# GpSimd waits for VectorE's normalised rows behind each root of the second norm

## Chip, cores and metric
One core of one Trainium2 chip. The metric is the device time of the kernel in microseconds (us); a smaller one is better.

## The reference
1024 rows of 256 features (4 x 256 tokens) pass through two residual layers.

```
x = x + attn_experts(layernorm(x))   # 4 experts, picked by token id; expert e:
                                     #   g = silu(h @ W[e].T); u = h @ W[e].T; y = (g * u) @ W[e].T
x = x + ffn(layernorm(x))            # shared expert + top-2 of 8 experts:
    base_y = silu_mul(h @ base_gate_up) @ base_down          # 256 -> 2 x 512 -> 256
    probs = softmax(h @ gate_w);  w, idx = top_k(probs, 2);  w = w / w.sum()
    out = sum over the two of  w * (silu_mul(h @ expert_gate_up[e]) @ expert_down[e])
```

The layer norms have no weights: (x - mean) / sqrt(var + 1e-5). All is float32.

## The kernel before, in words
The rows are cut into 8 tiles of 128 rows (NT = 8). Each float32 matrix operand is split in two parts, a high part (a copy in the type fp32r) and a low part (the value minus the high part); a product is three matmul passes over these parts (`product`, L879 to L889). The high parts are made by ScalarE (`high`, L441), the low parts of activations by VectorE (`low`, L568), and those of weights by GpSimd (`low_part`, L354 to L358: one subtraction of 128 x 1024 elements between SBUF tiles).

**First pass** (up to about 100 us). Tile by tile, TensorE does `step(i)` (L957): the up product of tile i, the ranks of tile i-3, the turn (transposes) of the next tile, the turn of the second norm's rows of tile i-2 (`norm_turn`), the down product of tile i-1, the gate's logits of tile i-2, and the turn of tile i's hidden rows. VectorE does its `step(i)` (L696): low part of the hidden rows (`a_low`), the normalised rows of the second norm (`norm2`, L628), the gated products (L637), two more low parts, the slots of the rows (`slot_rows`, with "seen" at L620), the first norm of tile i+2 (`norm1`, L593) and `add_and_choose` (L655): the residual add (L661), variance (L680, semaphore r_var), the choice of two experts, the one-hot sum "both" (L692) and a copy of the one-hots (L693). norm2 of a tile stands one step behind its variance in VectorE's queue.

GpSimd's part of the first pass is the loop at L380: for each tile the root of the variance (`root`, L375: a power of -0.5 over 128 x 1, semaphore r_rstd), then the low part of the weights' chunk or chunks that fall due (`low_parts`, one chunk a turn, two in the turn i = 1 and two at L388), then the two row stores of tile i-3 (`scatter`, L360: indirect DMAs of normalised rows to their places in DRAM). Behind the loop stand the last root, the stores of tiles 5 to 7, low parts, and three pads (stores of zeros behind the rows of an expert).

The chunks of weights go round a ring of 4 raw slots: SyncE loads chunk h when the low part of chunk h-4 is made (L251), ScalarE makes the high part, GpSimd the low part. Of the shared expert and the first five of the eight experts the weights are split this way; GpSimd loads and splits the other three later.

**Second part.** Five tiles of the shared expert, then 23 routed tiles in a table that VectorE works out (L773 to L804; t_row at L796), then three more shared tiles, and the mixing of the routed rows. The first routed tile's load waits for all row stores, all pads and the table (L292 to L296).

The semaphore r_xn counts VectorE's norm2 (L628); TensorE's norm_turn and ScalarE's keep wait on it before the change.

Of the kernel before, what the change touches and what calls it, by code (L numbers as in the profile page):

```python
# [20 lines left out]
def xattn_moe_ffn(nc, x, token_ids, ctx_w, gate_w, base_gate_up, base_down, expert_gate_up, expert_down, out):  # L21
# [39 lines left out]
    with ExitStack() as ctx:  # L61
# [6 lines left out]
        def sem(name):  # L68
            return ctx.enter_context(nc.semaphore(name))
# [120 lines left out]
        r_bn, r_mv, r_var, r_rstd, r_xn = sem("r_bn"), sem("r_mv"), sem("r_var"), sem("r_rstd"), sem("r_xn")  # L190
# [137 lines left out]
        def _(pool):  # L328
# [42 lines left out]
            def low_parts(i):  # L371
                for h in range(FIRST_CH[i], FIRST_CH[i] + STEP_CH[i]):
                    low_part(h)

            def root(i):  # L375
                pool.wait_ge(r_var, i + 1)
                g.tensor_tensor(rstd2[:, :], veps2[:, :], neg_half[:, 0:1], ALU.pow).then_inc(r_rstd, 1)

            low_parts(0)
            for i in range(1, NT):  # L380
                root(i - 1)
                low_parts(i)
                if i >= 3:
                    scatter(i - 3)
            root(NT - 1)
            scatter(NT - 3)
            scatter(NT - 2)
# [715 lines left out]
```

## Time and profile before

| | us |
|---|---|
| runs of the kernel before | 275.14, 275.57, 278.47 (median 275.57) |
| the profiled execution, its own time | 276.77 |
| its span, first to last instruction | 275.1 |
| mean granted TensorE clock in it | 0.944 |
| TensorE busy | 231.0 (84%) |
| VectorE busy | 155.5 (57%) |
| ScalarE busy | 106.0 (39%) |
| GpSimd busy | 132.7 (48%) |

The rows that follow come from that one execution. In them PE is TensorE's matmul, PEld its weight load, DVE VectorE, ACT ScalarE, POOL GpSimd and SP SyncE. Positions are microseconds from the span's start. The text in brackets at the end of a timeline row is how long the engine stood idle in front of it, and what ended that.

### The profile page before, as it was taken

The page shows a single profiled execution, that of the slowest core. Times are in us where ns is not written, and L with a number is a line of the kernel's source. Part 1 is how long each engine was busy: PE and PEld are TensorE (multiplying, and loading weights), DVE is VectorE, ACT ScalarE, POOL GpSimd, SP SyncE. Part 2 cuts the span into 40 slices and gives each one's busy share as a digit, 9 for nine tenths or more (in the row PEclk, how much of TensorE's full clock was granted, in tenths as well). Part 3 has the DMA queues.
Part 4 walks back from the last instruction along what each step waited for, and adds up shares of the span by engine and source line. Part 5 has one row for each costly group of instructions (what it writes and reads, how often), then busy time and mean ns, then how long its engine had stood idle before and what let it go on. Part 6 is the DMA issues. An engine that isn't in the chain of part 4 may idle for free.

```text
span 275.1 us, 5166 instructions
## 1 busy us (share of the span) xinstructions
PE 231.0 (84%) x1380; PEld 203.1 (74%) x1381; DVE 155.5 (57%) x401; ACT 106.0 (39%) x190; POOL 132.7 (48%) x106
## 2 busy tenths in 40 slices
PE   0559897797797498781995999999999999999993
PEld 0548787596587486671884889888898988889892
DVE  1396987969986944889441234343333433333676
ACT  2375543334343215350461333434344343433420
POOL 2139750615633626676060049989996000047720
PEclk9997997989997987996898899999999999999999
DMA  6744752031234037470055113435311111135551
GB/s 194 287 150 152 200 185 95 19 117 65 88 114 136 32 82 251 132 238 13 22 175 188 41 57 115 145 121 145 122 49 65 38 57 57 57 95 159 164 156 57
DMA packets 21484, 31.89 MB, mean 116 GB/s; under 512 B 2688, under 2 KB 17408, under 8 KB 21472
## 3 DMA queue, kind: packets, MB, share of 16 engines
q1 hardware_dynamic: 18496, 22.43, 25.7%
q0 software_dynamic: 2976, 9.31, 10.4%
q8 instruction: 6, 0.10, 0.1%
q14 instruction: 6, 0.05, 0.1%
HBM read 22.43 MB, written 9.31 MB: 115 GB/s over the span
## 4 chain that ended last, share of the span: by engine, by line
PE 70%; DVE 13%; DMA 8%; issue 5%; ACT 2%; SPq 1%; DVEq 0%
PE ps_up L887 32%; PE ps_dn L887 25%; PE ps_at L876 7%; DMA x_in<-rows_in 4%; DMA raw<-in_ctx_dram 3%; DVE t_row L796 3%; PE ps_xT L876 2%; DVE aT_lo L568 2%; DMA raw<-in_L_ffn_base_down_dram 1%; DVE xn L628 1%; PE ps_x L876 1%; DVE both L692 1%; DVE xres L841 1%; ACT hid L477 1%; PE ps_up L899 1%
## 5 line engine op out<-in xcount | busy, mean ns | idle before, releaser
L357 POOL TENSOR_TENSOR w_lo<-raw,w_hi 128x1024 fp32r<-128x1024 f32 x27 | 64.1, 2388 | 9.6 <-ACT w_hi L441 8.9
L887 PE MATMUL ps_up<-w_lo,xT_hi 128*128 (+1 forms) x156 | 53.6, 426 | 2.0 <-DVE w_lo L568 2.0
L568 DVE TENSOR_TENSOR aT_lo<-ps_at,aT_hi 128x512 fp32r<-128x512 f32 (+1 forms) x39 | 31.1, 797 | 42.6 <-ACT aT_hi L441 42.3
L887 PE MATMUL ps_up<-w_hi,xT_lo 128*128 (+1 forms) x156 | 49.8, 401 | 0.0
L887 PE MATMUL ps_up<-w_hi,xT_hi 128*128 (+1 forms) x156 | 49.0, 396 | 0.0
L736 DVE TENSOR_TENSOR hid<-hid,ps_up 128x512 f32<-128x512 f32 x31 | 21.3, 687 | 40.1 <-PE ps_up L887 38.9
L441 ACT ACTIVATE aT_hi<-ps_at 128x512 fp32r<-128x512 f32 (+1 forms) x39 | 26.7, 685 | 38.1 <-PE ps_at L876 38.1
L887 PE MATMUL ps_dn<-w_hi,aT_lo 128*128 128x256 f32 (+1 forms) x188 | 32.6, 309 | 7.0 <-DVE aT_lo L568 7.0
L887 PEld LDWEIGHTS ps_up<-w_hi,xT_lo 128*128 128x128 f32 x156 | 30.2, 193 | 6.8
L887 PEld LDWEIGHTS ps_up<-w_hi,xT_hi 128*128 128x128 f32 x156 | 29.9, 192 | 6.9
L887 PE MATMUL ps_dn<-w_lo,aT_hi 128*128 128x256 f32 (+1 forms) x188 | 34.2, 315 | 0.7 <-ACT aT_hi L441 0.7
L887 PEld LDWEIGHTS ps_dn<-w_hi,aT_lo 128*128 128x128 f32 x188 | 28.7, 217 | 7.4 <-DVE aT_lo L568 7.4
L430 POOL DMA_INDIRECT raw<-rows_done,back x16 | 15.5, 968 | 37.2 <-DMA rows_done<-y_out 32.6
L887 PEld LDWEIGHTS ps_up<-w_lo,xT_hi 128*128 128x128 f32 x156 | 27.3, 197 | 6.1 <-issue 2.6
L414 POOL TENSOR_TENSOR w_hi<-raw,zeros 128x1024 fp32r<-128x1024 f32 x9 | 21.7, 2407 | 20.4 <-PE ps_dn L887 20.1
L887 PE MATMUL ps_dn<-w_hi,aT_hi 128*128 128x256 f32 (+1 forms) x188 | 30.8, 296 | 0.0
L876 PE MATMUL ps_at<-ident,hid 128*128 128x128 f32 x188 | 29.1, 288 | 1.9 <-DVE hid L637 1.9
L441 ACT ACTIVATE xT_hi<-ps_xT 128x256 fp32r<-128x256 f32 x39 | 14.9, 383 | 36.5 <-PE ps_xT L876 36.5
L519 ACT ACTIVATE hid<-ps_up 128x512 f32<-128x512 f32 x31 | 18.5, 598 | 26.4 <-PE ps_up L887 26.3
L887 PEld LDWEIGHTS ps_dn<-w_lo,aT_hi 128*128 128x128 f32 x188 | 26.9, 204 | 1.1 <-ACT aT_hi L441 0.9
L887 PEld LDWEIGHTS ps_dn<-w_hi,aT_hi 128*128 128x128 f32 x188 | 27.5, 208 | 0.0
L876 PEld LDWEIGHTS ps_at<-ident,hid 128*128 128x128 f32 x188 | 22.5, 147 | 2.1 <-DVE hid L637 2.1
(118 smaller groups left out, 253.4 us busy)
## 6 DMA issues: line engine op xcount, KB each, us to landing
raw<-_ffn_expert_gate_up_dram SPq DMA_DIRECT2D x10, 512.0 KB, 3.8
x_in<-rows_in SPq DMA_DIRECT2D x31, 128.0 KB, 2.1
raw<-_ffn_expert_gate_up_dram POOLq DMA_DIRECT2D x6, 512.0 KB, 3.8
rows_done<-y_out SPq DMA_DIRECT2D x23, 128.0 KB
raw<-n_L_ffn_expert_down_dram SPq DMA_DIRECT2D x5, 512.0 KB, 3.8
raw<-n_L_ffn_expert_down_dram POOLq DMA_DIRECT2D x3, 512.0 KB, 4.5
raw<-in_ctx_dram SPq DMA_DIRECT2D x1, 1024.0 KB, 7.4
raw<-_L_ffn_base_gate_up_dram SPq DMA_DIRECT2D x2, 512.0 KB, 8.3
```

Of the source, the lines that this page charges most:

```text
L357: g.tensor_tensor(w_lo[:, w:w + CH], raw[:, (h % RAW) * CH:(h % RAW + 1) * CH], w_hi[:, w:w + CH], ALU.subtract).then_inc(w_los, 1)
L414: g.tensor_tensor(w_hi[:, w:w + CH].rearrange("p (f d) -> p f d", d=D), raw[:, (h % RAW) * CH:(h % RAW + 1) * CH].rearrange("p (f d) -> p ...
L430: g.indirect_dma_start(out=got[:, TOPK * i + k, :], out_offset=None, in_=ys[0:RT_TILES * P, :], in_offset=bass.IndirectOffsetOnAxis(ap=bac ...
L441: a.activation(out, src, ACT.Copy).then_inc(done, 1)
L477: a.activation(hid[:, c], ps_up[:, c], ACT.Silu).then_inc(a_silu, 1)
L519: a.activation(hid[:, 0:I], ps_up[:, 0:I], ACT.Silu).then_inc(f_silu, 1)
L568: v.tensor_tensor(out, src, hi, ALU.subtract).then_inc(done, 1)
L628: v.tensor_scalar(xn2[:, :], xres[:, ds(i, 1), :].rearrange("p a d -> p (a d)"), mv2[:, 0:1], rstd2[:, 0:1], ALU.subtract, ALU.mult).then_ ...
L736: v.tensor_tensor(hid[:, 0:I], hid[:, 0:I], ps_up[:, I:GU], ALU.mult).then_inc(f_act, 1)
L796: chain(v.tensor_tensor(t_row[:, :], t_row[:, :], t_start[:, :], ALU.subtract))
L876: last = nc.tensor.transpose(dst[:, k * P:(k + 1) * P], src[:, k * P:(k + 1) * P], ident[:, :])
L887: last = m(dst, lhs(k)[a], rhs(k)[b], start=(n == 0 and k == 0), stop=(n == len(parts) - 1 and k == ks - 1))
```

## The change
In `root`, behind the power that makes the root of tile i, GpSimd waits until VectorE has made the normalised rows of tile i. What follows in GpSimd's queue (low parts of weights, row stores, the next root) comes behind this wait. `root` is called eight times.

```diff
             def root(i):
                 pool.wait_ge(r_var, i + 1)
                 g.tensor_tensor(rstd2[:, :], veps2[:, :], neg_half[:, 0:1], ALU.pow).then_inc(r_rstd, 1)
+                pool.wait_ge(r_xn, i + 1)
 
             low_parts(0)
             for i in range(1, NT):
```

## Rows read from the trace of the kernel before

**Rows 1.** The page: TensorE's busy tenths and granted clock, 40 slices.

```profile
PE   0559897797797498781995999999999999999993
...
PEclk9997997989997987996898899999999999999999
```

**Rows 2.** Stretches: length; PE, PEld, DVE, ACT, POOL busy; clock; DMA; GB/s.

```profile
31.70:39.08 7.38, 6.17 (x47) 5.65 (x46) 6.35 (x21) 3.23 (x6) 4.58 (x3) 1.00 0.88 273
38.08:49.04 10.96, 9.17 (x57) 8.24 (x56) 8.80 (x29) 4.14 (x7) 2.93 (x2) 0.84 0.22 74
49.04:60.15 11.11, 9.40 (x57) 8.32 (x56) 8.93 (x30) 4.24 (x7) 5.06 (x4) 0.85 0.25 84
60.15:69.75 9.60, 7.68 (x57) 6.76 (x56) 8.90 (x30) 4.13 (x7) 4.92 (x4) 1.00 0.24 83
69.75:79.43 9.68, 7.95 (x58) 6.84 (x56) 8.67 (x30) 4.24 (x7) 4.91 (x4) 1.00 0.32 107
79.43:90.80 11.37, 9.15 (x55) 8.12 (x53) 8.38 (x29) 3.97 (x7) 4.92 (x4) 0.85 0.31 93
90.80:99.20 8.40, 4.79 (x29) 4.79 (x30) 5.63 (x18) 1.29 (x2) 4.87 (x4) 0.80 0.10 35
```

**Rows 3.** Waits: who waited for whom: us in total, times, longest.

```profile
PE ps_x L876 <- DVE xn L628: 9.0, 7, 2.1
...
PE ps_rt L946 <- DVE both L692: 7.8, 5, 3.8
```

**Rows 4.** Timeline of one step, 59 to 69 us: start, duration, engine, line.

```profile
59.25 0.42 DVE L661 TENSOR_TENSOR xres<-ps_dn,xres 128x256 f32 x1 [1.76 <-PE ps_dn L887]
...
60.93 0.56 POOL L377 TENSOR_TENSOR rstd<-veps,neg_half 128x1 f32<-128x1 f32 x1 [5.57 <-DVE veps L680]
...
61.47 2.38 POOL L357 TENSOR_TENSOR w_lo<-raw,w_hi 128x1024 fp32r<-128x1024 f32 x1
61.55 2.33 DVE L693 COPY hot_all<-hot 128x16 f32 x1
...
64.94 0.40 DVE L628 TENSOR_SCALAR xn<-xres,mv,rstd 128x256 f32 x1
...
65.39 0.44 PE L876 MATMUL ps_x<-ident,xn 128*128 128x128 f32 x2 [1.92 <-DVE xn L628]
...
67.66 0.15 DVE L620 TENSOR_TENSOR seen<-seen,both 128x8 bf16<-128x8 bf16 x1
...
68.86 0.42 DVE L661 TENSOR_TENSOR xres<-ps_dn,xres 128x256 f32 x1 [0.27 <-PE ps_dn L887]
```

**Rows 5.** Timeline: a row store of GpSimd beside VectorE's copy.

```profile
102.63 1.04 POOL L365 DMA_INDIRECT rows_in<-xn_all,slots  x1 [0.20 <-issue]
...
103.34 0.29 DVE L693 COPY hot_all<-hot 128x16 f32<-128x16 f32 x1
```

**Rows 6.** Timeline of the first second norm, 31 to 36 us.

```profile
31.14 4.79 POOL L357 TENSOR_TENSOR w_lo<-raw,w_hi 128x1024 fp32r<-128x1024 f32 x2
...
31.76 1.91 DVE L628 TENSOR_SCALAR xn<-xres,mv,rstd 128x256 f32<-128x256 f32 x1
...
33.59 1.65 DVE L637 SCALAR_TENSOR_TENSOR hid<-hid,mask,ps_up 128x256 f32<-128x256 f32 x4
```

**Rows 7.** Timeline at the end of the first pass, 91 to 95 us.

```profile
94.41 0.18 PE L946 MATMUL ps_rt<-seen,ones 128*128 128x8 bf16 x1 [3.76 <-DVE both L692]
```

**Rows 8.** Timeline: the same pass of eight matmuls in two steps.

```profile
44.70 1.91 PE L887 MATMUL ps_dn<-w_hi,aT_lo 128*128 128x256 f32 x8
...
66.62 1.12 PE L887 MATMUL ps_dn<-w_hi,aT_lo 128*128 128x256 f32 x8
```

**Rows 9.** Timeline of the routing table, 121 to 130 us.

```profile
121.00 7.40 DVE L796 TENSOR_TENSOR t_row<-t_row,t_start 1x23 f32<-1x23 f32 x1
...
121.39 6.97 POOL L357 TENSOR_TENSOR w_lo<-raw,w_hi 128x1024 fp32r<-128x1024 f32 x3
...
129.74 1.22 PE L887 MATMUL ps_dn<-w_hi,aT_lo 128*128 128x256 f32 x4 [6.66 <-DVE aT_lo L568]
```

## The prediction, made before the change was run

> **What bounds the kernel now.** I read the page first. TensorE is busy 84% of the span, but its clock row and its busy row both dip in the first third [rows 1]. So the next view is the table by stretches, cut where TensorE begins the up product of a tile [rows 2]. Each of these stretches is one step of the first pass (attention experts, second norm, gate), with the same work in it. They last 9.6 to 11.4 us, and in none of them is TensorE busy throughout; in three the granted clock is 0.84 or 0.85 as a mean, in two it is 1.00. From about 150 us to the end the page shows TensorE full at full clock [rows 1]; nothing there depends on how GpSimd orders the first pass.
>
> The view of waits names who keeps TensorE waiting in the first pass: VectorE's normalised rows (9.0 us over 7 turns) and VectorE's one-hot sum "both" (7.8 us over 5) [rows 3]. The timeline of one step shows why VectorE is late [rows 4]. VectorE adds ps_dn at 59.25, makes the variance, GpSimd makes the root at 60.93 and at once starts a low part of 2.38 us (61.47). VectorE's copy of 16 elements a row, L693, starts at 61.55 and takes 2.33 us: it ends when the low part ends. The same copy takes 0.29 us at 103.34, where only a row store of GpSimd runs beside it [rows 5]. So a short VectorE operation between SBUF tiles is held for the rest of GpSimd's low part. Queued behind it are aT_lo (L568) and the normalised rows (L628, 64.94), and TensorE, whose up product is long done, idles 1.92 us before the turn at 65.39. The pattern is there in all 7 steps of the pass: the victim is L693 or L692 ("both") in six of them, and in the first step L628 itself (31.76, 1.91 us against 0.40) [rows 4, 6, 7].
>
> **The change part by part.** It adds eight waits on GpSimd, one behind each root. Nothing is removed, and no instruction changes. Queued behind the wait of tile i-1 are the low part or parts of loop turn i, the two row stores of tile i-3, and the next root. Behind the eighth wait stand the row stores of tiles 5 and 6, two low parts, the stores of tile 7 and three pads; the first routed tile's load waits for all stores and pads.
>
> *Where the low part lands.* It now starts behind L628, not behind the root. Behind L628 VectorE runs the gated products, xT_lo and x2_lo, each with one operand in PSUM. That such operations run beside a low part is shown at 33.59: four gated products in 1.65 us inside GpSimd's two low parts that run from 31.14 to 35.93 [rows 6]. The first operation between SBUF tiles is "seen" (L620) at 67.66, 2.3 us behind the end of L628 (64.94 + 0.40 = 65.34) [rows 4]. The low part would then last from 0.1 to 2.5 us behind that end, so it catches L620 by 0.2 us. I count 0.2 us of VectorE time per step as its cost.
>
> *VectorE's cycle.* From the add at 59.25 to the add at 68.86 is 9.61 us. Take off 2.33 - 0.15 = 2.18 us of the held copy (0.15 is what L620, of a like size and not held, takes) and 0.27 us in which it waited for TensorE: 7.2 us of its own [rows 4]. With 0.2 for L620 and up to 0.2 for row stores that now fall beside its small operations (L693's 0.29 there against some 0.15 [rows 5]) it is 7.4 to 7.6 us.
>
> *TensorE's cycle.* The step 60.15 to 69.75 is 9.60 us at clock 1.00 with 1.92 us idle: 7.7 us of work. The step 69.75 to 79.43 has 7.95 us of busy time in 9.68 [rows 2, 4]. So 7.7 to 7.95, and TensorE becomes the bound of the step, ahead of VectorE by 0.1 to 0.5 us. I take 7.9 us, if the clock stays at its upper level.
>
> *GpSimd's cycle.* Behind L628: low part until 2.5, two row stores until about 5.2 (1.04 us each [rows 5], and some 0.5 us for the gaps, an estimate), and the next variance comes 1.7 us behind the add (60.93 against 59.25), that is about 5.2 us behind L628. The root takes 0.56, so it is there 2.3 us behind the add, and its reader L628 comes no sooner than 3.5 us behind it (64.94 - 2.18 - 59.25). GpSimd has over 1 us to spare before its lateness reaches VectorE. Bounds for what the eight waits cost by themselves: 0 if that slack holds, and if it did not hold by one row store, 1 us per step, 7 us in all. I take 0.
>
> The sum against the profiled execution (276.77 us, span 275.1):
> - First step, 31.70 to 38.08: L628 no longer loses 1.5 us; TensorE's idle share of the window is 7.38 - 6.17 = 1.2 us, which goes. But this loop turn has two low parts, 4.8 us together. They will run from 32.3 to 37.1 (L628 ends at 31.76 + 0.40) and hold the next norm of the first kind (L593), which VectorE reaches 2.4 us behind L628, about 34.6. Now the add comes 3.4 us behind L628's end at 33.67, at 37.1; with TensorE 1.2 us sooner it could begin at 35.9, and it begins at 37.2: 1.3 us late, of which 0.5 us is VectorE's slack per step. So -1.2 + 0.8. If VectorE gets in between the two low parts, the 0.8 is 0.
> - Four steps, 38.08 to 79.43: 41.35 us become 4 x 7.9 = 31.6: -9.75.
> - The step 79.43 to 90.80: 11.37 becomes 7.9: -3.45.
> - 90.80 to 99.20: here TensorE stands 3.76 us until "both" is there [rows 7]; "both" is held by the low part as L693 was, so some 2.2 us of that go. 1.5 us of standing is left, and then two transposes and a down product, 3.4 us at full clock (65.39 to 68.86 [rows 4]): 5.0 in place of 8.4, -3.4.
> - Behind 99.2: 0. The eighth wait holds the stores of tile 5 until L628 of tile 7, by at most the distance from a root to L628's end in the step shown (61.49 to 65.34, 3.9 us). But the stores of tile 6 wait for slots that VectorE makes behind that same L628 (L751 ahead of L754), so the queue could go no further than one tile's stores anyway: bounds 0 and 3.9, and I take 0. Low parts, pads and expert loads keep their distance from the routing table. All of it just comes earlier.
>
> Sum -17.0 us: 276.77 - 17.0 = 259.8. The profiled execution was 1.2 us above the median of the runs shown (275.57), so against the median **258.6 us**.
>
> One rule of the Trainium skill is weighed here. The trace shows one VectorE subtraction of 23 elements, L796, that starts at 121.00 and takes 7.40 us while GpSimd runs three low parts back to back (6.97 us from 121.39); TensorE then stands 6.66 us [rows 9]. *SBUF — State Buffer*, section "SBUF: two separate sides", says that VectorE (in a two-port mode, or with two SBUF inputs) and GpSimd share one pair of ports as an exclusive lock held for the whole instruction, and the other blocks. By that rule a victim waits for one low part, 2.4 us, and the trace agrees at L693 (2.33) but not at L796 (7.40). By the rule alone this wait would be some 5 us shorter, and the sum would give 253.6 us; by the row it stays.
>
> **The rivals.**
> 1. *The clock does not recover.* TensorE's passes of 8 matmuls take 1.91 us at the low level and 1.12 at the high one [rows 8]. Steps at 0.84 or 0.85 last 33.44 us for three where the two at 1.00 would make 28.92: 4.5 us. In 90.80 to 99.20 it is another 1.2. If TensorE drops just as often, 5.7 us of my 17 are not there: 264.3. For it: the step 60.15 had 1.92 us of idle and no drop, so idle time alone doesn't decide. Against: TensorE has hardly any idle time left, and where it has none, from 150 us on, the clock is full.
> 2. *The stall moves.* If the low part catches L620, L622 or L593 for most of its length, VectorE's cycle is 7.2 + 2.2 = 9.4 in place of 7.9. Over six steps 9 us are given back: 267.6, with the clock loss 273. It happens if GpSimd starts the low part more than 1 us behind L628; one engine follows another here within 0.1 us (TensorE's turn at 65.39 behind L628's end at 65.34), which speaks against it.
> 3. *The routing table escapes.* If L796 meets only one low part behind the changed timing, TensorE's wait of 6.66 shrinks by about 5 us: 253.6. For it: in the first pass every victim got in behind one low part, even with a second queued. Against: that stretch keeps its order.
> 4. *Slower: the clock stays at half through the whole pass.* Place: the seven steps. Price: 7.7 us of work at 1.91 / 1.12 is 13.1 us per step, against 10.6 as the mean of the six now; six times 2.5 is +15, so 290. It decides from a mean granted clock under about 0.75 in the pass. For it: four of the seven stretches already have drops. Against: every drop shown follows standing time.
> 5. *It does nothing*: if low parts rarely meet victims. The rows speak against it, 7 of 7.
>
> **How the numbers follow.** Forecast 0.55, clock 0.16, stall moves 0.11, table escapes 0.12, slower 0.03, nothing 0.03. The range runs from the table's case to the milder moved stall: 253 to 268; it leaves out some 0.15. A measurement of this kernel can tell about 2%, so 5.5 us, from no change: faster is under 270.1. Faster: forecast, clock, table and half of the moved stall, 0.89; same: 0.08; slower 0.03.
>
> **What would show it.** Right: L693, L692 and L628 at 0.2 to 0.4 us in every step; low parts starting 0.1 us behind L628; steps of 7.7 to 8.1 us with the granted clock at 1.00; L620 or L593 held by less than 0.5 us except once near 34.5; the routed tiles 17 us earlier and otherwise unchanged. Wrong: L620, L622 or L593 above 1 us in most steps; root (L377) starting more than 0.3 us behind its variance; TensorE waiting for L628 in the loop; a clock under 0.9 between 38 and 85 us; a different length of L796; or a stretch behind the pass that grew.

## The result, and the profile after

The changed kernel takes 257.38 us (median of 10 runs, 254.93 to 258.23), the one before 275.64 (10 runs, 273.35 to 278.47). The ratio is 0.934, with a 95% interval of 0.930 to 0.937: 18.3 us faster. 258.6 was forecast, with a range of 253 to 268.

The profiled execution of the changed kernel is at the fast end of its runs: 254.92 us, span 253.3, against 276.77 and 275.1 before. The spans are 21.8 us apart, the medians 18.3; so the list of where it went, at the end of this section, adds up to more than the result. An execution more than 1.5% above the fastest of its kernel counts as slow and stays out of the ratios and intervals; here that is one of the four runs of experiment 6 (254.5 us) and up to two of the seven of the kernel before beside experiments 5 to 12. Behind the added line, line numbers are one higher than before (L628 is L629, L692 is L693, L693 is L694, L620 is L621, L593 is L594).

The page, TensorE's busy and clock rows:

```profile
PE   0578999999979769179879999999999999999993
...
PEclk9979999999999999959999999999999999999999
```

Against [rows 1] the clock has no dip in the slices of the pass (5 to 12) any more; two are left, in slice 3, ahead of it, and in slice 18, behind it. TensorE's busy row still has a 7 in slice 12, where the last step stands. The stretches, cut where TensorE begins an up product, as in [rows 2] (only the first row starts elsewhere than the first row there), with the same columns:

```profile
28.33:35.51 7.18, 7.04 (x52) 6.33 (x50) 6.03 (x17) 3.80 (x7) 4.89 (x3) 1.00 0.73 233
35.51:42.98 7.47, 7.47 (x58) 6.78 (x56) 6.71 (x29) 4.02 (x7) 3.44 (x3) 1.00 0.45 147
42.98:50.75 7.77, 7.70 (x58) 6.76 (x56) 6.88 (x30) 4.10 (x7) 4.40 (x4) 1.00 0.25 80
50.75:58.51 7.76, 7.69 (x58) 6.76 (x56) 6.89 (x30) 4.09 (x7) 5.16 (x5) 1.00 0.36 126
58.51:66.08 7.57, 7.57 (x58) 6.77 (x56) 6.54 (x30) 4.02 (x7) 4.98 (x5) 1.00 0.38 127
66.08:73.60 7.52, 7.52 (x55) 6.60 (x53) 6.40 (x29) 3.75 (x6) 5.19 (x5) 1.00 0.40 117
73.60:78.36 4.76, 3.23 (x29) 3.23 (x29) 4.35 (x18) 1.41 (x2) 2.56 (x3) 1.00 0.28 103
```

In the five full steps (35.51 to 73.60) length and TensorE's busy time are the same figure or 0.07 apart, and the clock is 1.00 in every row: TensorE bounds these steps. In the last row it still stands 1.5 us. VectorE's busy time per step fell from 8.4 to 8.9 us to 6.4 to 6.9, by 2.0 to 2.1: that is the held time. The waits of [rows 3], 9.0 us for the normalised rows and 7.8 for the one-hot sum, are now:

```profile
PE ps_x L877 <- DVE xn L629: 0.2, 1, 0.2
...
PE ps_rt L947 <- DVE both L693: 4.1, 3, 1.9
```

The timeline of one step, to be laid beside [rows 4]:

```profile
49.85 0.42 DVE L662 TENSOR_TENSOR xres<-ps_dn,xres 128x256 f32 x1 [0.27 <-PE ps_dn L888]
...
51.53 0.56 POOL L377 TENSOR_TENSOR rstd<-veps,neg_half 128x1 f32<-128x1 f32 x1
...
52.15 0.17 DVE L694 COPY hot_all<-hot 128x16 f32 x1
...
53.69 0.40 DVE L629 TENSOR_SCALAR xn<-xres,mv,rstd 128x256 f32 x1
...
54.15 0.44 PE L877 MATMUL ps_x<-ident,xn 128*128 128x128 f32 x2
...
54.17 2.41 POOL L357 TENSOR_TENSOR w_lo<-raw,w_hi 128x1024 fp32r<-128x1024 f32 x1 [2.08 <-DVE xn L629]
...
56.40 0.20 DVE L621 TENSOR_TENSOR seen<-seen,both 128x8 bf16<-128x8 bf16 x1
...
57.61 0.42 DVE L662 TENSOR_TENSOR xres<-ps_dn,xres 128x256 f32 x1 [0.27 <-PE ps_dn L888]
```

GpSimd stands 2.08 us in its new wait. The copy takes 0.17 us (2.33 before), the normalised rows start 3.8 us behind the add (5.7 before), and TensorE's turn follows them without standing. "seen", which the low part now just touches, takes 0.20 us. GpSimd is back with its root at 51.53, 0.1 us behind the variance.

Two more places of the pass. In the first step the two low parts run while VectorE reaches the first norm:

```profile
31.17 4.80 POOL L357 TENSOR_TENSOR w_lo<-raw,w_hi 128x1024 fp32r<-128x1024 f32 x2 [0.90 <-DVE xn L629]
...
33.24 0.49 DVE L594 TENSOR_SCALAR xn<-xres,mv,rstd 128x256 f32<-128x256 f32 x1
```

VectorE got in between them, so the 0.8 us that I had charged did not come. And in the last turn a hold remains:

```profile
76.69 2.40 POOL L357 TENSOR_TENSOR w_lo<-raw,w_hi 128x1024 fp32r<-128x1024 f32 x1 [1.71 <-DVE xn L629]
...
77.03 2.08 DVE L621 TENSOR_TENSOR seen<-seen,both 128x8 bf16<-128x8 bf16 x1
```

There are no gated products between norm and "seen" in VectorE's queue at this point, so "seen" comes 0.3 us behind the low part's start and is held to its end. It costs nothing that can be seen: the next low part of VectorE's (79.20) needs the turn of 78.36 and ScalarE's copy of it, which ends at 79.16.

The routing table, to be laid beside [rows 9]:

```profile
100.06 7.41 DVE L795 SCALAR_TENSOR_TENSOR t_row<-t_exp,t_iota 1x23 f32<-1x23 f32 x1
...
100.45 6.98 POOL L357 TENSOR_TENSOR w_lo<-raw,w_hi 128x1024 fp32r<-128x1024 f32 x3
...
109.02 1.22 PE L888 MATMUL ps_dn<-w_hi,aT_lo 128*128 128x256 f32 x4 [6.67 <-DVE aT_lo L569]
```

It is the same stall of 7.4 us, one instruction earlier, all of it 21 us sooner. Stretch by stretch in the two profiled executions: up to the up product at 38.08 (now 35.51) -2.6 us; the four steps 41.35 to 30.57, -10.8; the next step 11.37 to 7.52, -3.85; from there to the first shared up product (99.23, now 78.50) 8.43 to 4.90, -3.5; all behind it 175.9 to 174.8, -1.1. Sum -21.8.

### The profile page after: what moved, and what is told of

It is laid out like the page before. It is cut to its first block, busy times and chain, and to the rows that moved or that the text cites. A ratio compares the mean times of both kernels' runs of the same rounds, so it can differ in the third digit from the quotient of the medians.

```text
span 253.3 us, 5173 instructions
## 1 busy us (share of the span) xinstructions
PE 221.5 (87%) x1380; PEld 194.5 (77%) x1381; DVE 143.8 (57%) x401; ACT 105.4 (42%) x190; POOL 133.2 (53%) x106
## 4 chain that ended last, share of the span: by engine, by line
PE 75%; DVE 12%; DMA 7%; issue 2%; ACT 2%; SPq 1%; DVEq 0%
PE ps_up L888 38%; PE ps_dn L888 24%; PE ps_at L877 7%; DMA x_in<-rows_in 4%; DVE t_row L795 3%; PE ps_xT L877 3%; DMA raw<-in_ctx_dram 3%; DVE xres L842 1%; DVE gap L683 1%; ACT hid L478 1%; DVE aT_lo L569 1%; PE ps_x L877 1%; DVE xn L594 1%; PE ps_rt L938 1%; PE ps_up L900 1%
## 5 line engine op out<-in xcount | busy, mean ns | idle before, releaser
L888 PE MATMUL ps_up<-w_lo,xT_hi 128*128 (+1 forms) x156 | 52.8, 420 | 2.4 <-DVE w_lo L569 2.2
L888 PE MATMUL ps_dn<-w_hi,aT_lo 128*128 128x256 f32 (+1 forms) x188 | 29.6, 288 | 7.0 <-DVE aT_lo L569 7.0
L888 PE MATMUL ps_dn<-w_lo,aT_hi 128*128 128x256 f32 (+1 forms) x188 | 31.9, 299 | 0.7 <-ACT aT_hi L442 0.7
L415 POOL TENSOR_TENSOR w_hi<-raw,zeros 128x1024 fp32r<-128x1024 f32 x9 | 21.7, 2411 | 18.6 <-PE ps_dn L888 18.3
L888 PEld LDWEIGHTS ps_dn<-w_hi,aT_lo 128*128 128x128 f32 x188 | 25.7, 195 | 7.4 <-DVE aT_lo L569 7.4
L888 PE MATMUL ps_dn<-w_hi,aT_hi 128*128 128x256 f32 (+1 forms) x188 | 29.3, 286 | 0.0
L877 PE MATMUL ps_at<-ident,hid 128*128 128x128 f32 x188 | 27.7, 278 | 1.4 <-DVE hid L638 1.4
L888 PEld LDWEIGHTS ps_dn<-w_lo,aT_hi 128*128 128x128 f32 x188 | 25.0, 190 | 1.1 <-ACT aT_hi L442 0.9
L888 PEld LDWEIGHTS ps_dn<-w_hi,aT_hi 128*128 128x128 f32 x188 | 25.8, 195 | 0.0
L877 PEld LDWEIGHTS ps_at<-ident,hid 128*128 128x128 f32 x188 | 21.5, 142 | 1.6 <-DVE hid L638 1.6
```

The source lines that it names most:

```text
L415: g.tensor_tensor(w_hi[:, w:w + CH].rearrange("p (f d) -> p f d", d=D), raw[:, (h % RAW) * CH:(h % RAW + 1) * CH].rearrange("p (f d) -> p ...
L877: last = nc.tensor.transpose(dst[:, k * P:(k + 1) * P], src[:, k * P:(k + 1) * P], ident[:, :])
L888: last = m(dst, lhs(k)[a], rhs(k)[b], start=(n == 0 and k == 0), stop=(n == len(parts) - 1 and k == ks - 1))
```

## Experiments

Each was timed in three rounds beside the kernel before on the same chip. "Before" is 274.3 us in the first four, 274.5 in the next four, 274.7 in the last four. The second four ran on another chip than the rest, so against the changed kernel (ratio 0.934) they are compared by ratio. The edits of experiments 1 and 3 are shown against the changed kernel.

**1. A wait that ends earlier.** GpSimd waits for the one-hot sum, not for the normalised rows.

```diff
-                pool.wait_ge(r_xn, i + 1)
+                if i > 0:
+                    pool.wait_ge(r_both, i)
```

> Edit: behind the root GpSimd waits for VectorE's one-hot sum (L693) of the same step, not for the normalised rows. The low part then starts about 0.1 us behind that sum, so it no longer hits it, but it still runs over the normalised rows (L629), which VectorE reaches 1.2 to 1.3 us later. Theory (where the low part lands decides): L629 or the copy L694 is held, by 1.1 to 1.3 us if it is L629, in every step; VectorE's cycle is 8.4 to 8.6 us; 262 to 268 us, between the two kernels. Rival (it is enough that the low part does not follow the root at once): as the changed kernel, 257 us.

Measured: 263.2 us, ratio 0.962 (0.955 to 0.969). One step of it:

```profile
55.56 0.17 DVE L695 COPY hot_all<-hot 128x16 f32 x1
...
55.69 2.38 POOL L357 TENSOR_TENSOR w_lo<-raw,w_hi 128x1024 fp32r<-128x1024 f32 x1 [0.19 <-DVE both L694]
...
57.10 1.12 DVE L630 TENSOR_SCALAR xn<-xres,mv,rstd 128x256 f32 x1
...
58.28 0.44 PE L878 MATMUL ps_x<-ident,xn 128*128 128x128 f32 x2 [0.79 <-DVE xn L630]
```

The copy escapes, the normalised rows are held instead (1.12 us against 0.40; 1.3 to 1.5 in the last steps), and TensorE stands 0.79 us. Three steps in a row last 8.48 us, inside the 8.4 to 8.6 of the theory. It isn't enough to keep the low part away from the root: the rival falls.

**2. The same wait, the same work, another landing.** The two row stores go ahead of the low part.

```diff
                 root(i - 1)
-                low_parts(i)
                 if i >= 3:
                     scatter(i - 3)
+                low_parts(i)
```

> Edit: the changed kernel with the two row stores ahead of the low part in the turns i = 3 to 7. The wait and the work are the same; the low part starts 2.7 us later, behind the stores. Theory: it now runs over the first norm (L594), the add's small operations or 'seen', one of them held by 1 to 2.3 us per step in five steps; VectorE's cycle is up to 9.4 us there, so 5 to 9 us are given back: 262 to 267 us, with the clock falling again up to 270. Rival (the wait as such helps, by order of GpSimd and TensorE): 257 us.

Measured: 264.7 us, ratio 0.966 (0.959 to 0.972).

```profile
59.16 2.72 DVE L621 TENSOR_TENSOR seen<-seen,both 128x8 bf16<-128x8 bf16 x1
...
59.46 2.39 POOL L357 TENSOR_TENSOR w_lo<-raw,w_hi 128x1024 fp32r<-128x1024 f32 x1
```

"seen" starts 0.3 us ahead of the low part and still ends with it; it takes 2.7 to 3.0 us in four steps. The clock falls again in one of them, where TensorE stands 0.57 and 1.27 us, so a part of the 7 us given back is the clock's:

```profile
51.49:62.76 11.27, 9.42 (x58) 8.34 (x56) 10.75 (x35) 4.25 (x7) 5.73 (x5) 0.85 0.32 101
```

So the wait gains 9.6 us with one order of the queue behind it and 18 with the other.

**3. The wait at every other root** (0, 2, 4, 6).

```diff
-                pool.wait_ge(r_xn, i + 1)
+                if i % 2 == 0:
+                    pool.wait_ge(r_xn, i + 1)
```

> Edit: the wait stands only behind the roots 0, 2, 4 and 6 (four of the seven that have a low part behind them). Theory (each step has its own stall, and losing it is worth the same everywhere): steps with the wait have no held operation over 0.5 us, the others have L693 or L694 held by 2.2 us; 18 us x 3/7 = 8 us are given back: about 265 us, 262 to 268. Rival (a chain through the whole pass, all or nothing): near 257 or near 275.

Measured: 263.3 us, ratio 0.962 (0.955 to 0.968). The stretches, columns as above:

```profile
36.13:45.63 9.50, 7.71 (x58) 6.77 (x56) 8.81 (x29) 4.13 (x7) 3.37 (x3) 1.00 0.33 113
45.63:53.40 7.77, 7.69 (x57) 6.76 (x56) 6.88 (x30) 4.10 (x7) 4.40 (x4) 1.00 0.25 81
53.40:62.99 9.59, 7.69 (x58) 6.76 (x56) 8.92 (x30) 4.13 (x7) 5.65 (x5) 1.00 0.34 118
62.99:70.56 7.57, 7.57 (x58) 6.76 (x56) 6.54 (x30) 4.02 (x7) 4.45 (x4) 1.00 0.29 94
```

Steps without the wait last 9.5 to 9.6 us, steps with it 7.6 to 7.8. Each wait pays by itself. An unhelped step costs 1.8 to 2.0 us more than the same step of the changed kernel, with the clock at 1.00; before, three of the steps cost 3.3 to 3.9 us more than the changed kernel's.

**4. No low parts in the pass.** On the kernel before, the low parts of chunks 4 to 11 are made for 8 of 1024 columns; the rest of them is left out.

```diff
+            def thin_part(h):
+                pool.wait_ge(w_his, h + 1)
+                w = ring_at(h)
+                g.tensor_tensor(w_lo[:, w:w + 8], raw[:, (h % RAW) * CH:(h % RAW) * CH + 8],
+                                w_hi[:, w:w + 8], ALU.subtract).then_inc(w_los, 1)
...
+                if part == 1:
+                    for h in range(FIRST_CH[1], FIRST_CH[NT]):
+                        g.memset(w_lo[:, h * CH:(h + 1) * CH].bitcast(F32), 0.0)
...
-                low_parts(i)
+                for h in range(FIRST_CH[i], FIRST_CH[i] + STEP_CH[i]):
+                    thin_part(h)
```

> Edit on the kernel before: no new wait; the low parts of the turns i = 1 to 7 (chunks 4 to 11) are made for 8 of 1024 columns, and the rest of these low parts is left out (zeros, written once near the start). That takes GpSimd's 2.4 us pieces away from the first pass. Theory (the held VectorE operations are the whole gain): no held operation in the pass, about as fast as the changed kernel, 255 to 258 us. Rival (GpSimd's low parts slow something else too, or the new wait costs something): faster than the changed kernel by more than 3 us; or, if the gain of the change comes from something else, near 270.

Measured: 261.6 us, ratio 0.953 (0.947 to 0.960), 4 us above the changed kernel and outside what I expected. The timeline shows that most of the difference comes from how I built this version:

```profile
7.23 7.20 POOL L353 MEMSET w_lo<- 128x1024 f32 x8
...
8.22 6.26 DVE L597 TENSOR_SCALAR ge<-ids 128x8 f32<-128x8 int32 x2
```

The eight memsets that fill the omitted columns hold small VectorE comparisons for 6.3 us, and the up product that starts at 35.51 in the changed kernel (35.85 in experiment 12) starts at 39.44. In the pass itself the four steps last 7.47, 7.77, 7.79 and 7.56 us, the changed kernel's 7.47, 7.77, 7.76 and 7.57:

```profile
46.91:54.68 7.77, 7.69 (x58) 6.76 (x56) 6.84 (x30) 4.10 (x7) 2.95 (x4) 1.00 0.37 123
```

With the late start taken off (3.6 to 3.9 us, an estimate from these starts) it is 257.7 to 258.0. So the new wait reaches in these steps what no low parts at all would reach, and costs nothing there.

**5 to 8. The stall that was left.** Four edits try the same cure on the hold of 7.4 us at the routing table. The first:

```diff
+            pool.wait_ge(t_to, 1)
             for i in range(NT + 1, len(STEP_CH)):
                 low_parts(i)
```

> Edit: the changed kernel, and behind the three pads GpSimd waits for VectorE's routing table (t_to) before the low parts of chunks 14 to 17. Theory (the same held-operation mechanism, here for 7.4 us because three low parts stand back to back): no operation of the table is held, TensorE's wait of 6.7 us in front of the down product nearly goes, the three low parts start 0.5 to 1 us later than now; 251 to 252.5 us. Rival (the table's chain or the loads behind it set the time anyway, or the later low parts delay the expert loads): 256 to 258 us.

Measured: 248.7 us, ratio 0.912 (0.902 to 0.922). The time is lower than the 251 to 252.5 that I expected. Against the changed kernel that is 8.7 us by the medians, which come from different chips, and 5.9 us by the ratios; with this interval a gain above the expected 5 to 6.5 is not shown. The last part of the table is still held, and TensorE stands 4.0 us for it:

```profile
103.10 2.30 DVE L812 SCALAR_TENSOR_TENSOR shift<-start_f,ebase 128x8 f32<-128x8 f32 x1
...
105.43 2.42 DVE L814 TENSOR_TENSOR moved<-hot_all,shift 128x128 f32<-128x128 f32 x1
```

The second lets one of the low parts go ahead of the wait:

```diff
             for i in range(NT + 1, len(STEP_CH)):
                 low_parts(i)
+                if i == NT + 1:
+                    pool.wait_ge(t_to, 1)
```

> Edit: as e5_table_first, but the low part of chunk 14 goes ahead of the wait and the others come behind it. By the rule of an exclusive pair held for one instruction, the table's operation is held for the rest of one low part: 2.4 us, not 7.4; the time is 2 to 2.5 us above e5_table_first, 253.5 to 255. Rival (the long hold has another cause than the low parts queued behind the first): 7 us held again, or none.

Measured: 252.4 us over all four runs; the ratio, 0.920 (0.910 to 0.930), rests on three of them (250.7, 250.8 and 254.0 us, median 250.8). That is under the expected 253.5, but 2.1 us above the first, in the distance that was expected; the intervals overlap, so the distance is not shown. The trace is that of the fourth run (254.5 us) and is read for the length of the hold alone.

```profile
102.04 2.88 DVE L792 TENSOR_TENSOR reach_s<-reach,start_f 1x184 f32<-1x184 f32 x1
...
102.30 2.40 POOL L357 TENSOR_TENSOR w_lo<-raw,w_hi 128x1024 fp32r<-128x1024 f32 x1
```

One low part in the queue holds 2.9 us, three hold 7.4. The third edit splits the pair of low parts ahead of the last stores, on top of the first:

```diff
-            low_parts(NT)
+            low_part(FIRST_CH[NT])
+            pool.wait_ge(r_both, NT)
+            low_part(FIRST_CH[NT] + 1)
             scatter(NT - 1)
```

> Edit: e5_table_first, and of the pair of low parts behind the stores of tile 6 the second one waits for the last one-hot sum. Theory: the subtraction that the pair now holds for 2.5 us (L683) is held for 0.2 us or less; TensorE's wait of 1.9 us for the one-hot sum goes, but the second low part may hold the slots' conversion or the table's first operations for up to 2 us: between 2 us faster than e5_table_first and equal to it. Rival: no difference, as the loads behind it set the end.

Measured: 247.8 us, ratio 0.906 (0.898 to 0.913), against the first's 0.912 (0.902 to 0.922): the intervals overlap, so no difference is shown. The fourth puts the table's wait alone on the kernel before:

> Edit: the kernel before (no wait behind the roots), with only the wait for the routing table. Theory (the two stalls are independent and add up): the same 5 to 6.5 us gained as e5_table_first gains on the changed kernel: 268.5 to 270.5 us. Rival (the pass's late end covers it): 275.

Measured: 268.0 us, ratio 0.978 (0.970 to 0.987). The interval lies clear of no change, but reaches across a gain of 2%, below which a difference is not counted, so the verdict is unclear. By the ratios 5.9 us are gained there and 5.9 on the changed kernel: the two gains are consistent with adding up, within intervals of 2 to 3 us.

**9 and 10. Waiting longer.** The wait is for the last table, without and with the split pair.

```diff
-            pool.wait_ge(t_to, 1)
+            pool.wait_ge(t_back, 1)
```

> Edit: the changed kernel; the low parts of chunks 14 to 17 wait for VectorE's last table (t_back) and not only for the routing table. Theory: the three operations that e5_table_first still held (L812, L814, L819, 2.0 to 2.4 us each) are free, TensorE's 4.0 us wait goes down to under 1.5; these low parts start about 3 us later; 245 to 247.5 us. Rival (the later low parts now delay the expert weights): 248 or more, with TensorE waiting for w_lo or for the loads.

> Edit: e9_until_back and the split pair of e7_split_last_pair together. Theory: the gains add up, 0.5 to 1 us under e9_until_back: 244 to 247 us. Rival: no difference between the two.

Measured: 245.5 us (ratio 0.899, 0.889 to 0.909) and 245.9 us (0.897, 0.889 to 0.906): both in the expected ranges, and the split shows no further gain, where 0.5 to 1 us was expected. In the first all four low parts stand behind the table,

```profile
104.91 9.47 POOL L357 TENSOR_TENSOR w_lo<-raw,w_hi 128x1024 fp32r<-128x1024 f32 x4 [4.15 <-DVE back L819]
```

and the waits of 4 and 6.7 us in front of the down product are gone. This version beats both kernels: 29 us under the kernel before.

**11. Why three low parts hold one operation.** A memset of one column of a scratch tile between the low parts, on the changed kernel.

```diff
             for i in range(NT + 1, len(STEP_CH)):
+                g.memset(breath[:, i:i + 1], 0.0)
                 low_parts(i)
```

> Edit: the changed kernel with a memset of one column of a scratch tile ahead of each of the low parts 14 to 17, no new wait. It asks why one table operation is held for three low parts. If a break between two low parts lets VectorE in: held 2.4 to 2.9 us, then up to two further operations held; 252 to 256 us. If GpSimd's next operation takes the ports whatever it is: held 7.4 us or more as before, 257 to 258 us.

Measured: 255.7 us, ratio 0.934 (0.926 to 0.941). The time lies in the first case's range, but the trace speaks for the second:

```profile
99.43 7.47 DVE L795 TENSOR_SCALAR t_used<-t_iota,stop_f 1x23 f32<-1x23 f32 x1
```

The hold is 7.47 us as before; a short GpSimd operation in between doesn't let VectorE in. The time itself is not shown to differ from the changed kernel's in experiment 12 (ratio 0.939, 0.931 to 0.947).

**12. The changed kernel again**, beside the last three.

> The changed kernel itself, beside the three others on one chip: 256 to 258.5 us, TensorE's step in the pass 7.5 to 7.8 us again.

Measured: 256.8 us, ratio 0.939 (0.931 to 0.947); its four steps add up to 30.56 us, the changed kernel's first profile to 30.57.

## Why the prediction was right, point by point

- *The stall and its cause.* Right. VectorE's short SBUF operations were held by GpSimd's low part; experiments 1 to 3 move, shorten or bring back the hold, and the steps follow. Experiment 4 takes the low parts away and gets the same steps as the wait.
- *Where the low part lands.* Right in the loop: "seen" takes 0.16 to 0.20 us in four steps and 0.43 in the fifth. Missed: in the last turn "seen" is held 2.08 us, since there the gated products don't stand in between. I priced the eight waits as if all turns had the same queue behind the norm; it was covered by TensorE's work.
- *GpSimd's slack.* Right: its root follows the variance by 0.1 us in the loop and by 0.5 us once, at the last root, where it was still storing rows.
- *The size of the step.* 7.9 us was forecast, from 7.7 to 7.95; it is 7.47 to 7.77, mean 7.6. That is the term that was mis-sized: 10.8 us in four steps in place of 9.75, and 3.85 in place of 3.45 in the next. The 7.95 came from the step 69.75 to 79.43, with two stops of TensorE in it (0.84 and 0.89 us); the same step without them, 58.51 to 66.08 in the changed kernel, has 7.57 us of busy time.
- *The first step.* -1.2 + 0.8 was forecast; the 0.8 did not come (VectorE got in between the two low parts). 1.5 us of the -2.6 lie ahead of the changed code: the turn in front of the first second norm already begins at 30.63 against 32.13. In experiment 8, whose code is that of the kernel before up to there, it begins at 30.58, so this is a difference between executions. The row from which I took TensorE's idle time, 31.70 to 39.08, reaches 1.0 us into the next step; the 1.2 us are right all the same, as they are one wait:

```profile
33.72 0.44 PE L876 MATMUL ps_x<-ident,xn 128*128 128x128 f32 x2 [1.21 <-DVE xn L628]
```

- *The stretch to 99.2.* -3.4 forecast, -3.5 measured.
- *Behind it.* 0 forecast, -1.1 in the profiled pair.
- *The clock.* Right: 1.00 in all steps of the pass, so the rival that would have left 5.7 us on the table did not come. How much of the gain is the clock's was not tried by itself. An estimate from the rows: the two steps that had 1.00 before gained 1.8 and 2.1 us, the three at 0.84 and 0.85 gained 3.3 to 3.9, so some 4.7 us of the 14.6 in these five steps came with the clock. In the three steps of experiment 1 and the four of experiment 3 it is 1.00 with TensorE standing 0.8 us in each step of the first and 1.8 to 1.9 in each step without the wait of the second, and in one step of experiment 2 it is 0.85 with 1.8 us, so the standing time doesn't decide by itself. The prediction read full clock from about 150 us on; the row has one more dip there, in slice 23 (151 to 158 us).
- *The routing table.* It stayed held for 7.41 us, as the row had it. The rule that I had weighed against it, from the Trainium skill (*SBUF — State Buffer*, section "SBUF: two separate sides": a pair of ports locked for one whole instruction), fits the holds of the pass and, in its length, experiment 6's 2.88 us with one low part queued, and not this one; here the measurement decides. The rival's price of 5 us was for a hold by one low part in place of three. Experiment 6 has that hold and gains 3.8 us by the ratios (0.920 against 0.934), with intervals wide enough for 5. The 11 us of experiment 9 come with all holds of the table gone.

## What to carry to other kernels

Look for VectorE instructions whose duration is far above that of their shape and ends with a GpSimd instruction over SBUF; the cost is not that time, but what is queued behind the victim and feeds the bound engine. The cure is to place GpSimd's long pieces by a wait so that they run beside VectorE's PSUM operations, and to look at each turn of the loop, its ends above all, for what VectorE has there. If one such wait pays, look for the next hold: here one more line gave 11 us beside the first one's 18.

## What the runs showed of the hardware

- How long a victim is held varies with how it arrives, and that stays open. VectorE operations that arrived early in a low part ran at its end even with another one queued (experiment 5: L812 and L814, one low part each). One that arrived 0.3 to 0.4 us ahead of the first of three, while a pad was being issued, was held 7.3 to 7.5 us by all three, in the kernel before, in the changed one and in experiments 1 to 4 and 11, whichever instruction of the table it was. Near a boundary between two low parts it went both ways: one that arrived 0.3 us ahead of it got in (33.24), one that arrived 0.16 us ahead of it was held through the second low part, 2.54 us (L683 at 90.39 in the changed kernel). A memset in between did not help (experiment 11).
- Memsets hold too, though they read nothing: in experiment 4 a comparison that arrived at 8.15, 0.9 us behind the start of eight memsets of 0.9 us each, was held 6.31 us, to the end of the last.
- Row stores issued by GpSimd by themselves cost VectorE's small operations little: the add of 49.85, with stores beside it (49.00 to 51.48 in the changed kernel), comes 3.84 us ahead of its norm's start, that of 42.08, with none, 3.84 too; the longest copy seen beside one took 0.29 us against 0.17 [rows 5]. A store with a low part right behind it is another matter. In experiments 2 and 6 the victim began 0.3 us ahead of the low part, during a store or a pad. At the 0.15 us that "seen" usually takes, experiment 2's would have ended before the low part began, and it was held all the same. The cause of that is open.
